# Attention's masks on GpSimd, rope and normalisation on DVE, and a new order of products and projection slots

### What is the reference?

```python
def attention(x, Wq, Wk, Wv, Wo):                   # x (4, 2048, 2048), 32 query heads, 8 key heads, 64 wide
    q, k, v = heads(x @ Wq), heads(x @ Wk), heads(x @ Wv)
    q, k = rope(q, cos, sin), rope(k, cos, sin)     # interleaved even and odd elements
    scores = q @ k.T / 8, causal mask               # each key head serves 4 query heads
    return merge(softmax(scores) @ v) @ Wo

x = layernorm(x + attention(x, Wq, Wk, Wv, Wo))
W = (wq - 128) * scale[:, None]                     # for gate, up (5632 wide) and down
x = layernorm(x + (silu(x @ Wg.T) * (x @ Wu.T)) @ Wd.T)
```

### What was edited?

The masks move from DVE to GpSimd (`pool_mask`). The multiplication by the reciprocals (`dve_norm`) and rope's addition (`dve_rope_add`) move from GpSimd to DVE. DVE does rope of both query blocks in one go, after the release of the pair's first block. PV_AT and Q_AT get other slots, and Q_FIRST, by which two projection slices stood ahead of the products, goes.

```diff
-PV_AT = {0: (1, (13, 14)), 1: (1, (15, 16, 17)), 2: (0, (15, 16, 17)), 6: (0, (0, 1)), 7: (1, (0, 1, 2)),
-         8: (0, (2, 3, 4)), 9: (1, (3, 4)), 11: (1, (5,)), 13: (0, (5, 6, 7, 8)), 14: (1, (6, 7, 8)),
-         15: (1, (9, 10, 11, 12)), 16: (0, (9, 10, 11, 12, 13, 14))}
-Q_AT = {0: (0, 3), 1: (3, 4), 2: (4, 5), 3: (5, 8), 4: (8, 12), 5: (12, 16), 6: (16, 19), 8: (19, 20),
-        9: (20, 22), 10: (22, 25), 11: (25, 29), 12: (29, 32)}
-Q_FIRST = (8, 11)
+PV_AT = {0: (1, (13, 14, 15)), 2: (0, (15, 16)), 3: (1, (16, 17)), 4: (0, (17,)), 6: (0, (0, 1)),
+         7: (1, (0, 1, 2, 3)), 9: (0, (2, 3, 4)), 10: (1, (4,)), 12: (1, (5,)), 13: (0, (5, 6, 7, 8)),
+         14: (1, (6, 7, 8, 9)), 15: (1, (10, 11, 12)), 16: (0, (9, 10, 11, 12, 13, 14))}
+Q_AT = {0: (0, 2), 1: (2, 6), 2: (6, 8), 3: (8, 9), 4: (9, 13), 5: (13, 16), 6: (16, 18), 7: (18, 19),
+        8: (19, 22), 9: (22, 23), 10: (23, 25), 11: (25, 30), 12: (30, 32)}
...
-        def dve_mask(v, p, u):
+        def pool_mask(g, p, u):
...
-            v.tensor_tensor(parts, parts, m, ALU.mult).then_inc(s_m, 1)
+            g.tensor_tensor(parts, parts, m, ALU.mult).then_inc(s_m, 1)
...
+        def dve_norm(v, p, b):
+            it = 2 * p + b
+            o = p * NO + b * 512
+            dve_recip(v, p, b)
+            v.wait_ge(s_nt, 4 * it + 4)
+            v.tensor_tensor(AoT[0:64, o:o + 512], Pc[0][0:64, :], RB[0:64, :], ALU.mult)
+            v.tensor_tensor(AoT[64:128, o:o + 512], Pc[1][64:128, :], RB[64:128, :],
+                            ALU.mult).then_inc(s_norm, 1)
...
         def dve_attn(v):
             for p in range(NP):
                 if p >= 1:
                     dve_release(v, p - 1, 1)
+                    dve_norm(v, p - 1, 1)
+                dve_release(v, p, 0)
+                if p < NP - 1:
+                    for b in range(2):
+                        dve_q_in(v, p + 1, b, Pq[b][:])
+                    for b in range(2):
+                        dve_q_out(v, p + 1, b)
+                dve_norm(v, p, 0)
+            dve_release(v, NP - 1, 1)
+            dve_norm(v, NP - 1, 1)
+
+        def pool_attn(g):
+            g.wait_ge(s_const, 32)
+            for p in range(NP):
+                for u in range(2):
+                    pool_mask(g, p, u)
+                if p == NP - 1:
+                    g.wait_ge(s_rd, 48)
+                    g.dma_start(Wob[0][:], wo_d[0, :, 12 * 512:]).then_inc(s_wob[0], 16)
                 for u in range(2, 5):
+                    pool_mask(g, p, u)
                 if p < NP - 1:
                     g.wait_ge(s_q, 2 * (p + 2))
...
+                for u in range(13, 18):
+                    pool_mask(g, p, u)
```

More of the change, by code:

```diff
@@ L308, in dve_rope_sin, with dve_rope_add @@
             v.tensor_tensor(sh, sh, sin, ALU.mult).then_inc(s_ss, 1)
[L311 to L314, removed]
+        def dve_rope_add(v, r, dst):
+            v.wait_ge(s_t1, r + 1)
+            v.wait_ge(s_ss, r + 1)
+            v.tensor_tensor(dst, T1[r % 2][:], Sh[r % 2][:], ALU.add).then_inc(s_rd, 1)
         def dve_q_in(v, p, b, src):
@@ L319, in dve_q_in, with dve_q_out @@
             dve_rope_in(v, 16 + 2 * p + b, src, cos, 128)
-        def dve_q_sin(v, p, b):
+        def dve_q_out(v, p, b):
             sin = Sk[:, b * 1024:(b + 1) * 1024].rearrange("p (s c) -> p s c", c=256)[:, :, 0:128]
             dve_rope_sin(v, 16 + 2 * p + b, sin, 128)
-        def q_add(eng, p, b):
             if p >= 2:
-                eng.wait_ge(s_s, NU * (p - 1))
-            rope_add(eng, 16 + 2 * p + b, qT[p % 2][:, b * 512:(b + 1) * 512])
+                v.wait_ge(s_s, NU * (p - 1))
+            dve_rope_add(v, 16 + 2 * p + b, qT[p % 2][:, b * 512:(b + 1) * 512])
         def dve_kv(v):
@@ L341, in dve_kv @@
                 dve_rope_sin(v, r, sin, 512)
-                rope_add(v, r, kT[:, j * S + nb * 512: j * S + (nb + 1) * 512])
+                dve_rope_add(v, r, kT[:, j * S + nb * 512: j * S + (nb + 1) * 512])
             for b in range(2):
                 dve_q_in(v, 0, b, Bk[4 + b][:])
-                dve_q_sin(v, 0, b)
-                q_add(v, 0, b)
+                dve_q_out(v, 0, b)
         def pe_scores(t, p, u):
@@ L439, in pe_attn @@
                         pe_scores(t, p, u)
-                    if u in Q_FIRST and p < NP - 1:
-                        pe_q_step(t, p + 1, *Q_AT[u])
                     if u in PV_AT:
@@ L446, in pe_attn @@
                             pe_pv(t, pp, turn, units)
-                    if u in Q_AT and u not in Q_FIRST and p < NP - 1:
+                    if u in Q_AT and p < NP - 1:
                         pe_q_step(t, p + 1, *Q_AT[u])
@@ L461, in act_attn @@
                                  AF.Exp, bias=np.float32(EXPB), scale=np.float32(0.125)).then_inc(s_e, 1)
-        def dve_mask(v, p, u):
+        def pool_mask(g, p, u):
             b, segs, masked = UNITS[u]
             n = NU * p + u
-            v.wait_ge(s_e, n + 1)
+            g.wait_ge(s_e, n + 1)
             parts = ExpT[:, (n % R) * 1024:(n % R + 1) * 1024].rearrange("p (e i c) -> p e i c", e=2, c=128)
@@ L499, in dve_recip @@
                         R16[:].unsqueeze(2).to_broadcast([128, 16, 32])).then_inc(s_nt, 1)
-        def norm_mul(eng, p, b):
+        def dve_norm(v, p, b):
             it = 2 * p + b
             o = p * NO + b * 512
[L504 to L508, removed]
+            dve_recip(v, p, b)
[3 more added lines that the diff above has]
+                            ALU.mult).then_inc(s_norm, 1)
@@ L510, in dve_attn @@
         def dve_attn(v):
-            v.wait_ge(s_const, 32)
             for p in range(NP):
-                dve_mask(v, p, 0)
-                dve_mask(v, p, 1)
                 if p >= 1:
                     dve_release(v, p - 1, 1)
-                    dve_recip(v, p - 1, 1)
-                for u in range(2, 5):
[L519 to L544, removed]
+                    dve_norm(v, p - 1, 1)
+                dve_release(v, p, 0)
@@ L545, in pool_attn @@
                 if p < NP - 1:
                     g.wait_ge(s_q, 2 * (p + 2))
[L547 to L555, removed]
+                if p + 4 < NP:
+                    g.dma_start(Wq[(p + 4) % 3][:], wq_d[p + 4]).then_inc(s_wq[(p + 4) % 3], 16)
@@ L558, in pe_tr @@
+                if p == NP - 2:
+                    g.dma_start(Woa[0][:], wo_d[0, :, 0:12 * 512]).then_inc(s_wo[0], 16)
+                for u in range(13, 18):
+                    pool_mask(g, p, u)
         def pe_tr(t, tt):
```

### Where does the old version spend its time?

How to read it: one execution, slowest core, us unless ns; L and a number is a source line. 1 busy time by engine, 2 the same in 40 slices (tenths; PEclk the granted TensorE clock), 3 DMA queues, 4 the chain that set the end, 5 groups by cost and what they waited for, 6 DMA issues and landing times.

```text
span 1527.7 us, 23557 instructions; the slowest of 8 cores (1521.8 to 1527.7 us)
## 1 busy us (share of the span) xinstructions
PE 1463.4 (96%) x8702; PEld 694.5 (45%) x8702; DVE 755.1 (49%) x1202; ACT 403.5 (26%) x436; POOL 238.1 (16%) x290
## 2 busy tenths in 40 slices
PE   5899999898988999999999999999999999999997
PEld 2344545454554445444444444444444444444443
DVE  0344888888886545522255222255222255222387
ACT  0102888888886006110000010000011000101022
POOL 6000343434343000111000101000101000110000
PEclk9999999999999999999999999999999999999999
DMA  9960110111008970466500666501566401566123
GB/s 142 186 103 15 29 29 16 29 29 29 16 2 218 194 141 15 83 124 109 98 1 12 113 124 115 93 1 19 107 123 123 84 1 25 108 117 124 29 87 134
DMA packets 40718, 120.15 MB, mean 79 GB/s; under 512 B 3872, under 2 KB 12192, under 8 KB 39072
## 3 DMA queue, kind: packets, MB, share of 16 engines
q0 software_dynamic: 33568, 98.68, 37.1%
q1 hardware_dynamic: 7040, 19.97, 3.9%
HBM read 208.91 MB, written 8.39 MB: 142 GB/s over the span
## 4 chain that ended last, share of the span: by engine, by line
PE 76%; DVE 8%; POOL 5%; ACT 4%; issue 4%; DMA 3%; DVEq 0%; POOLq 0%; ACTq 0%
PE Bk L683 40%; PE Bk L717 15%; PE Bk L577 7%; ACT ExpT L460 4%; PE Pq L395 3%; DVE ExpT L478 3%; PE Bk L232 3%; PE Bk L225 3%; PE Po L383 2%; DMA Xf<-x 2%; PE Ps L358 2%; POOL AoT L507 2%; DVE X L779 1%; DVE Tmp L776 1%; POOL qT L314 1%
## 5 line engine op out<-in xcount | busy, mean ns | idle before, releaser
L683 PE MATMUL Bk<-Xb,Wg 128*128 128x512 bf16 x1408 | 318.2, 379 | 0.0
L683 PE MATMUL Bk<-Xb,Wu 128*128 128x512 bf16 x1408 | 318.2, 379 | 0.0
L717 PE MATMUL Bk<-Wd,At 128*128 128x512 bf16 x1408 | 304.5, 379 | 0.0
L460 ACT ACTIVATE ExpT<-Ps 128x1024 bf16<-128x1024 f32 x288 | 285.5, 1023 | 62.7 <-PE Ps L358 57.0
L747 DVE SCALAR_TENSOR_TENSOR At<-Bk,Su,Gs 128x512 bf16<-128x512 f32 x88 | 66.1, 751 | 441.9 <-PE Bk L683 438.9
L727 ACT ACTIVATE Gs<-Bk,Sg 128x512 bf16<-128x512 f32 x88 | 60.5, 688 | 763.2 <-PE Bk L683 763.2
L717 PEld LDWEIGHTS Bk<-Wd,At 128*128 128x128 bf16 x1408 | 137.7, 98 | 166.2
L683 PEld LDWEIGHTS Bk<-Xb,Wu 128*128 128x128 bf16 x1408 | 137.7, 98 | 165.9
L683 PEld LDWEIGHTS Bk<-Xb,Wg 128*128 128x128 bf16 x1408 | 137.7, 98 | 165.6
L383 PE MATMUL Po<-ExpT,Vst 64*128 64x512 bf16 (+3 forms) x1536 | 166.8, 323 | 15.8 <-DVE ExpT L478 14.2
L856 POOL DMA_DIRECT2D Wd<-wd x44 | 23.4, 531 | 811.1 <-PE Bk L683 488.0
(11 more groups left out here) (76 smaller groups left out, 864.6 us busy)
## 6 DMA issues: line engine op xcount, KB each, us to landing
Wg<-wg POOLq DMA_DIRECT2D x44, 512.0 KB, 8.7
Wu<-wu POOLq DMA_DIRECT2D x44, 512.0 KB, 10.7
Wd<-wd POOLq DMA_DIRECT2D x44, 512.0 KB, 6.6
Wq<-wq POOLq DMA_DIRECT2D x16, 512.0 KB, 5.7
X<-xt SPq DMA_DIRECT2D x4, 2048.0 KB, 25.4
out<-X SPq DMA_DIRECT2D x7, 1024.0 KB, 3.9
Xf<-x POOLq DMA_DIRECT2D x12, 512.0 KB, 54.7
Woa<-wo POOLq DMA_DIRECT2D x4, 1536.0 KB, 21.4
```

The costliest lines, as they stand in the source:

```text
L460: a.activation(ExpT[:, (n % R) * 1024:(n % R + 1) * 1024], Ps[n % 2][:], AF.Exp, bias=np.float32(EXPB), scale=np.float32(0.125)).then_inc( ...
L683: mm = t.matmul(out[:], w[:, dc * 128:(dc + 1) * 128], Xb[:, dc * NO + th * 512: dc * NO + (th + 1) * 512], start=(dc == 0), stop=(dc == 15))
L717: mm = t.matmul(Bk[4 + k % 4][:], At[s][:, tt * 128:(tt + 1) * 128], Wd[s][:, fq * 512:(fq + 1) * 512], start=(s == 0), stop=(s == GRP - 1))
```

### How fast was the old version?

| | before |
|---|---|
| time, median of 3 runs | 1528.37 us |
| the profiled execution's own time | 1529.27 us |
| its span on the slowest core | 1527.7 us |
| PE busy | 1463.4 us, 96% |
| DVE busy | 755.1 us, 49% |
| ACT busy | 403.5 us, 26% |
| POOL busy | 238.1 us, 16% |
| granted TensorE clock, all cores | 0.994 to 0.997 of full speed |

### What did the forecast say?

TensorE was taken to bound attention's loop, with ScalarE close behind. Of its idle time, 1.9 us a pair or some 28 us over 15 pairs, about two thirds, 18 us, would come back: 1510 us, range 1500 to 1532 us.

### What happened to the run time?

Run time went up by 2.1%.

The changed kernel takes 1560.59 us (median), against 1528.37 us before. Over the executions that can be compared the ratio is 1.0206, with a 95% interval of 1.0182 to 1.0231: 2% slower. (The ratio leaves out the executions in which one die was disturbed; the others of the changed kernel took 1558.55 to 1561.34 us.)

A forecast was written before the change was run, and what follows sets the result against it.

The forecast's parts named there:

- TensorE bounds the loop and can win back its idle time of 1.9 us a pair: Attention's main loop: TensorE busy 73.0 of 80 us, a pair takes 21.5 us; 7.0/80*21.5 = 1.9 us idle can be won.
- 28 us at most: Attention's loop: TensorE's idle 1.9 us a pair over 15 pairs; about two thirds, 18 us, was expected back.
- The two waits: TensorE's idle causes, once a pair: products await DVE's masks (14.2 us in 14 times), scores GpSimd's rope addition (11.9 in 14).
- DVE comes to about 14.3 us a pair: DVE in attention's loop: from 18.5 us, loses masks worth 8.3 us, takes two additions and four half multiplications, 4.1 us.
- 4.2 us predicted: Rope after projection slot 12: 4.2 us to the first addition, where five slots last 6 us, so scores' wait should go.
- a risk for GpSimd's speed only: GpSimd's half multiplications already vary, 1.28 and 1.57 us, so its masks might take 2 us and more instead of 1.27.
- GpSimd just keeps up with the masks: Units 15 to 17, 0 to 4: eight masks, 1.27 us per 512 columns, take 8.9 us against eight slots' 9.2 us.
- The rival that the prediction named: GpSimd masks take 2 us and more; eight last 14 us, products wait 2 us more a pair; about 1560 us; slower: 8%.

### Why was the prediction wrong?

The prediction was 1510 us, in 1500 to 1532 us; measured were 1560.59 us, 2% slower than before.

**The main cause.** In attention's loop GpSimd now works through masks for 11 us on end in each head pair. Meanwhile DVE does operations with both inputs in SBUF: rope's additions and the multiplications by the reciprocals, which the change has moved there, and rope's multiplication by the sine, which was there before. Each that starts during a mask stands until the mask is done, and so they take up to 1.64 us instead of 0.68 us. They stand ahead of the release of Po, the PSUM tile in which the products with the values add up: DVE has to copy Po to Pc before TensorE can begin the next block's products. The copy comes 3.4 us late a pair, TensorE stands 2.7 us (35.7 us in 13 pairs) and then runs 3.4 us at half clock. With the masks cut to 8 of each 128 columns, and nothing else touched, the kernel took 1493.71 us; with 3.4 us a pair of other work given to DVE in that kernel it took 1557.41 us again.

**TensorE bounds the loop and can win back its idle time of 1.9 us a pair: right, and a little short.** With the masks cut, a stretch of 80 us shows TensorE busy all of it, where it was 73.0 us before, and the kernel was 1 - 0.9767 = 2.3% faster, about 35 us where the prediction saw 28 us at most. A pair took 19.1 us there, less than the 73.0/80*21.6 = 19.7 us a pair for which TensorE had been busy before, so the busy time held some 0.6 us a pair that could be won too. What that was is not shown.

**The two waits go: right.** The prediction named products that wait for a mask and scores that wait for rope's addition. In the changed kernel no product waits for a mask, and scores waited for rope once, 0.8 us.

**"DVE comes to about 14.3 us a pair": the step that failed.** The prediction priced each addition and multiplication that DVE takes on at 0.69 us. None of the rows that it names has that figure; in the kernel before, DVE did one such pair of multiplications, at the end of attention, with none of GpSimd's arithmetic beside them, in 0.68 and 0.69 us. In the changed kernel the sine's multiplication took 1.17 us on average, rope's addition 1.23 us, the two half multiplications 0.91 and 1.10 us. Over 80 us DVE is busy 62.9 us at 23.9 us a pair, that is 18.8 us, no less than before. Most of the miss is GpSimd's doing: with the masks cut DVE was busy 64.57 of 80 us at 19.1 us a pair, 15.4 us, and the last 1.1 us is the sum's own. The path went wrong with the price. Rope starts when the last slice of the query projection is done; its first addition was done 4.4 us after its start, 4.2 us predicted, but the chain behind it did not hold: rope took 7.5 us and the normalisation behind it 5.5 us, where they took 5.5 and 4.1 us with the masks cut. That this chain ends in the release of Po, and that TensorE would wait for it, the prediction doesn't say.

**The sign was in the profile before.** There DVE's masks of 256 columns took 887 ns on average and those of 512 columns 794 ns. A smaller operation of the same kind that takes longer is not priced by its size. The line's spread says the same (duration min, median, max in ns, kernel before):

```profile
L478 DVE TENSOR_TENSOR ExpT<-ExpT,Msk x146: 279/583/1494, 174.2 to 493.4; 128x512 bf16<-128x512 bf16 x88, 128x256 bf16<-128x256 bf16 x58
```

Looked at one by one, the masks with none of GpSimd's arithmetic beside them took 0.41 us for 512 columns and 0.29 us for 256; those that stood in one of GpSimd's operations for nearly all their time took 1.49 and 1.35 us at the median. So the kernel before paid for the same meeting, and the prediction took the masks away from DVE at the price with it (0.79 and 0.89 us) and gave DVE the new work at the price without it. GpSimd's own half multiplications, equal in size, took 1276 and 1569 ns. The prediction read this as a risk for GpSimd's speed only, and never asked what GpSimd's 10 us of masks a pair would do to DVE.

**"GpSimd just keeps up with the masks": right in effect, the price low.** A mask of 512 columns takes 1.51 us beside DVE, not 1.27 us. The slots given to the products leave room for it: with the masks in full and DVE's work ahead of the release cut by 2.7 us a pair, the kernel took 1505.25 us, within the range that the prediction gave.

**The rival that the prediction named, masks of 2 us and products that wait for them, about 1560 us, hit the time by luck.** The masks took 1.5 us and nobody waited for them. The chance given to a slower kernel by over 2% was 8%.

**The clock was left out.** The prediction priced a wait by its length. In the kernel before, no gap of the first 15 pairs was longer than 1.1 us and the clock stayed at 1.00 there. The last pair had one of 3.3 us, a wait for Wo's transfer, with a low clock behind it (the stretch right after it, its length, PE, PEld, DVE, ACT and POOL busy, then the clock):

```profile
474.10:480.00 5.90, 5.88 (x30) 2.49 (x32) 3.10 (x3) 2.05 (x2) 2.62 (x2) 0.53 0.94 224
```

In the changed kernel each gap of 2.7 us brings half clock behind it. When 1.7 us of each gap were filled with repeated matmuls, the time fell to 1540.02 us with no other gain. The Trainium skill ("TensorE: Matmul & The Clock Gate", section "What's actually happening") says that a clock gate follows how busy TensorE has been, with 1.2 and 2.4 GHz as its two levels; the trace agrees, 0.56 right behind the gap and 1.00 with the gap filled.

What was not tried: the old slots with the new division of work, so how much of the gain with cut masks comes from the slots alone stays open. Nor was a kernel tried that keeps the masks in full and all of DVE's work but gives the release more room, by a second pair of Pc tiles.

### What carries over to other kernels?

Before work is moved to GpSimd, list what DVE does at the same time with two inputs in SBUF, and price each of those at its own time plus the rest of a GpSimd operation; DVE's time saved by moving work away can come back whole. Look for operations in the old profile whose mean doesn't follow their size, or whose maximum is far above their minimum: they tell of such meetings. And price a standstill of TensorE at its length plus what the half clock behind it loses: here 2.7 us cost about 4.4 us (an estimate, 2.7 and the 1.7 us worked out from the windows), while 1.0 us brought no half clock.

### What did the runs show of the hardware?

- DVE's operations with two inputs in SBUF wait for GpSimd's as a whole, they don't share. One that starts during a mask ends a fixed time after the mask: 0.54 to 0.55 us with 512 columns, 0.05 us with 32 columns. Operations with one SBUF input (transposes 0.71 us, shuffles 0.73 us) took the same beside GpSimd and alone, and those with one of two inputs in PSUM took 0.67 us beside it and 0.69 us alone. The Trainium skill ("SBUF — State Buffer", section "Who interferes with whom") says that a DVE instruction with two SBUF inputs contends with a GpSimd instruction that reads SBUF, that the port pair they share is an exclusive lock, and that the order of issue decides who blocks. The trace agrees.
- GpSimd pays as well: in the changed kernel a mask of 256 columns took 0.66 us where no such operation of DVE was beside it and 1.13 us where one was, and one of 512 columns 1.15 and 1.60 us (medians; the 1.15 us from the kernel with the masks in full and DVE's work ahead of the release cut).
- TensorE's clock fell to half within 1.1 us of its return from each gap of 2.5 to 3.1 us in the changed kernel, for 3.4 us, 14 times in 14; in the kernel with the masks cut and 3.4 us of other work given to DVE, 13 times in 14. In the kernel with the masks in full and DVE's work ahead of the release cut, it fell after one gap of 2.2 us. It did not in any of the kernels after gaps of 0.8 to 1.4 us.
